# Masked context product of causal linear attention: two strips of 64 queries per head instead of four of 32

### What is the reference?

```python
h = _layernorm(x) * (1 + ca) + sa
q, k, v = split(h @ w_qkv.T + b_qkv)              # 16 heads of 32
q_prime, k_prime = elu(q) + 1, elu(k) + 1
kv_cumsum = cumsum(einsum('bhtd,bhte->bhtde', k_prime, v), axis=2)
context = einsum('bhtd,bhtde->bhte', q_prime, kv_cumsum)
norm = einsum('bhtd,bhtd->bht', q_prime, cumsum(k_prime, axis=2))
x = x + ga * ((context / (norm[..., None] + EPS)) @ w_out.T + b_out)
h = _layernorm(x) * (1 + cb) + sb
x = x + gb * ((silu(h @ w_gate.T) * (h @ w_up.T)) @ w_down.T)
```

### What was edited?

The strips of the masked scores that a matmul takes as weights are 64 queries wide instead of 32, and each head has two of them instead of four. The products, their sums and their order by head stay as they are; only `context_matmul` is touched.

```diff
                 at_col = (n % (H // 2)) * HV
-                for t in range(CH // HD):
-                    rows = slice(HD * t, HD * (t + 1))
+                for t in range(CH // (2 * HD)):
+                    rows = slice(2 * HD * t, 2 * HD * (t + 1))
                     last = pe.matmul(bank[u][rows, at_col:at_col + HV], masked[:, g, j, rows],
                                      v_rows[:, parity, c, n * HV:(n + 1) * HV], start=False,
                                      stop=(n % (H // 2) == H // 2 - 1), skip_group_check=True)
```

### What did one profiled run look like?

The page is one execution under the profiler, slowest core; times in us unless marked ns, Lnnn a source line. Parts: engine busy times, 40 slices in busy tenths (PEclk is TensorE's granted clock), DMA queues, the critical chain, the costliest instruction groups (busy, mean ns, idle before and its releaser), DMA issues.

```text
span 2266.1 us, 54214 instructions
## 1 busy us (share of the span) xinstructions
PE 2173.0 (96%) x23012; PEld 1876.5 (83%) x23012; DVE 1188.7 (52%) x2407; ACT 698.4 (31%) x1378; POOL 159.4 (7%) x180
## 2 busy tenths in 40 slices
PE   5999999999999999999999999999999999999998
PEld 4888888888888888888878888888888888888887
DVE  6766655665566565566663444434443444444443
ACT  4534333333333333343332222222222222222221
POOL 3210100011110101111010000000000000000000
PEclk9999999999999999999999999999999999999999
DMA  6221111111111111211151111001111001111101
GB/s 228 100 68 44 60 45 59 64 44 64 45 60 45 59 59 50 64 44 60 54 166 37 38 38 37 6 31 37 37 37 37 29 8 37 37 37 37 37 1 38
DMA packets 56641, 117.64 MB, mean 52 GB/s; under 512 B 4352, under 2 KB 4352, under 8 KB 56192
## 3 DMA queue, kind: packets, MB, share of 16 engines
q1 hardware_dynamic: 53840, 105.14, 14.1%
q0 software_dynamic: 2608, 9.44, 1.2%
HBM read 81.01 MB, written 33.56 MB: 51 GB/s over the span
## 4 chain that ended last, share of the span: by engine, by line
PE 93%; DVE 3%; issue 3%; ACT 0%; DMA 0%; POOL 0%; SPq 0%; DVEq 0%; ACTq 0%
PE bank L1259 31%; PE bank L1017 17%; PE bank L1268 15%; PE bank L1025 8%; PE bank L1092 8%; PE bank L1068 3%; PE bank L1048 3%; PE bank L1058 2%; PE bank L1034 1%; PE bank L1006 1%; PE bank L1087 1%; PE bank L1247 1%; PE bank L1078 1%; DVE qk L665 1%; DMA stage_m<-in_wmod_t 0%
## 5 line engine op out<-in xcount | busy, mean ns | idle before, releaser
L940 DVE TENSOR_TENSOR hid<-bank,sil 128x512 f32<-128x512 f32 x192 | 132.8, 692 | 584.8 <-ACT sil L608 584.8
L608 ACT ACTIVATE sil<-bank 128x512 f32<-128x512 f32 x192 | 114.8, 598 | 772.1 <-PE bank L1259 772.1
L1017 PE MATMUL bank<-hh,wqkv_h 128*128 128x256 f32 x1024 | 307.4, 300 | 5.8 <-DVE hl L660 4.3
L1017 PE MATMUL bank<-hl,wqkv_h 128*128 128x256 f32 x1024 | 299.5, 292 | 1.4 <-issue 1.4
L1259 PE MATMUL bank<-g_h,wg 128*128 128x512 f32 x768 | 300.5, 391 | 0.2 <-issue 0.2
L1268 PE MATMUL bank<-wd,hid_h 128*128 128x512 f32 x768 | 300.5, 391 | 0.2 <-DVE hid_l L945 0.2
L1017 PE MATMUL bank<-hh,wqkv_l 128*128 128x256 f32 x1024 | 299.2, 292 | 0.0
L1268 PE MATMUL bank<-wd,hid_l 128*128 128x512 f32 x768 | 299.0, 389 | 0.0
L1259 PE MATMUL bank<-g_h,wu 128*128 128x512 f32 x768 | 299.0, 389 | 0.0
L1259 PE MATMUL bank<-g_l,wg 128*128 128x512 f32 x768 | 298.9, 389 | 0.0
L1259 PE MATMUL bank<-g_l,wu 128*128 128x512 f32 x768 | 298.8, 389 | 0.0
(11 more groups left out here) (126 smaller groups left out, 3351.8 us busy)
## 6 DMA issues: line engine op xcount, KB each, us to landing
xb<-in_x SPq DMA_DIRECT2D x32, 512.0 KB, 4.6
xres<-in_x SPq DMA_DIRECT2D x64, 256.0 KB, 3.5
x_dram<-xres SPq DMA_DIRECT2D x64, 256.0 KB, 2.5
x1b<-x_dram SPq DMA_DIRECT2D x16, 1024.0 KB, 7.9
out_x<-y SPq DMA_DIRECT2D x15, 1024.0 KB, 5.2
piece<-in_w_ffn SPq DMA_DIRECT2D x32, 288.0 KB, 3.3
stage_m<-in_wmod_t SPq DMA_DIRECT2D x6, 1024.0 KB, 8.2
wg<-in_w_ffn POOLq DMA_DIRECT2D x1, 3072.0 KB, 15.0
```

What stands on the lines that cost most here:

```text
L608: act.activation(sil[:, k % 2], bank[4 + 2 * (k % 2)][:], ACT.Silu, scale=W_SCALE)\
L940: dve.tensor_tensor(hid[:, k % 2], bank[5 + 2 * (k % 2)][:], sil[:, k % 2], ALU.mult)\
L1017: last = pe.matmul((bank_b, bank_c)[g % 2][:, s * TB:(s + 1) * TB], ws[q][:, k, s * C + g * P:s * C + (g + 1) * P], hs[q][:, k], start=(r ...
```

### What were the times without the change?

| what | before |
|---|---|
| time, median of 3 runs | 2265.31 us (2263.19 to 2274.51) |
| time of the profiled execution, and its span | 2267.78 us, 2266.1 us |
| PE (matmul) busy | 2173.0 us, 96%, 23012 records |
| PEld (weight load) busy | 1876.5 us, 83%, 23012 records |
| DVE, ACT, POOL busy | 52%, 31%, 7% |
| chain that ended last | PE 93%, DVE 3%, issue 3% |
| share of L1068 (context) in that chain | 3% |
| share of L1078 (state) in that chain | 1% |
| mean granted TensorE clock | 0.985 |

### What was predicted before the run?

The prediction took TensorE to bound phase 1, waiting mostly for instructions that arrive late. From 2265 us it took off 13 us for the wait at L1078, streaming hardly moving, which gave 2252 us, range 2212 to 2268.

### What happened to the run time?

Run time stayed within half a per cent, up by 0.43%.

The changed kernel takes 2276.82 us (median of 20 runs, 2268.3 to 2289.12), the kernel before 2267.17 us (median of 20 runs): a ratio of 1.0043, 95% interval 1.003 to 1.0056. The change makes the kernel slower by about 10 us. The profiled execution of the changed kernel has a span of 2276.6 us against 2266.1 us.

What follows compares the result with a forecast made beforehand.

Steps and rivals of the forecast that it cites:

- the streaming would hardly move: In the contexts of phase 1: half as many matmuls, two at a time, each as long as before; most likely little change.
- strongest way to the other side: In the contexts: 64-column weight loads outlast the 33 streamed columns; 0.6 us x 64 = 38 us more, about 2290 us.
- the 20 us that the forecast itself allowed for longer contexts: Upper end of the allowance on the 77 us of context stretches, which ran from 12 us less to 20 us more.
- the wait at the state's update: Instruction wait at L1078, right behind a context of 256 instructions; halving those was to remove it, 13.3 us less.
- The waits behind the jump back: Two instruction waits per loop turn, at L1087 and L1048: 38 us, to stay if the loop is fetched anew every turn.
- The rival that the shorter loop is held: TensorE's phase 1 loop held like phase 2's: all 51 us of instruction waits go, about 2214 us; chance 0.3.
- The forecast's own count: Instructions in TensorE's phase 1 loop: roughly 2,370 before, 1,860 after the change.

### Why was the prediction wrong?

The forecast was 2252 us, in a range from 2212 to 2268; the changed kernel took 2276.82 us, 10 more than the 2267.17 before. A context, below, is the context of one chunk of 128 tokens: for each of 16 heads, the masked scores are loaded as weights, cut into strips of queries, and 33 columns of v are streamed through them. A turn is one turn of TensorE's loop over the attention, four chunks long.

**The main cause.** The changed kernel is slower because a record of a 64-query strip holds its strip nearly twice as long, 62 ns instead of 34, and only two strips work side by side where four did. So a context, from its first record to the next product, takes 1.99 us where it took 1.08. The spacing of a strip's own records follows its weight columns: 34 ns with 32, 62 ns with 64 and 109 ns with 128. With strips of 64, streaming 17 instead of 33 columns changed nothing (1.98 against 1.99 us a context). With two strips of 32 in place of two of 64, the same number of instructions and the other half of the queries left out, the spacing within a strip went back to 32 ns. So it is the width, and not the streamed columns, the number of strips in flight or a fixed floor per matmul. That the width acts through the loading of the weights is the reading that fits: the same 128 columns of weights per head and pass are loaded over two lanes instead of four. No run took the loads away from the matmuls. The Trainium skill, "TensorE: Matmul & The Clock Gate", section "LDWEIGHTS (loading the stationary operand)", gives a load as the columns divided by 1.2, in ns, which by estimate is 27, 53 and 107 for these widths. The measured spacings lie 2 to 9 ns above that, so the runs agree within that.

**The step that failed** was that the streaming would hardly move, "half as many matmuls, two at a time instead of four, each as long as before". The matmuls did run two at a time, but each held its strip for 62 ns instead of 34. The forecast thought in streamed columns, which had not changed, and left the weight columns, which had doubled, for its strongest way to the other side (about 2290 us, at a chance of 0.11 for all that is slower). There the mechanism was right and its size too small: 0.6 us a context was allowed for. From the start of the state's product to the end of the state's update, a chunk without a wait took 2.40 us before and 3.28 us after. That is 0.88 us a chunk, or 56 us over 64 chunks. The range was also narrower than its parts: the 20 us that the forecast itself allowed for longer contexts lead to 2272, past its end at 2268.

The trace of the kernel before held a price for the loads. The product with the state takes 128 weight columns at a time and streams 132 (operation, count, busy us, mean ns; then the chain's pieces of that product and of a projection that streams 512 columns):

```profile
L1058 PE MATMUL bank<-state,qk 128*128 128x132 f32 x136 | 18.1, 276 | 0.0
...
852.70 0.90 PE bank L1058 x8
...
865.33 5.69 PE bank L1025 x24
```

At 512 columns a record is 5.69 / 24 = 237 ns, so 132 columns should take 61; the state's product took 0.90 / 8 = 112 ns a record, about what a strip of 128 took later with 33 columns (109). By its weight columns that is 0.88 ns each, 56 ns for a strip of 64, and 64 records over two strips come to 1.8 us: an estimate that would have been near the measured 1.99.

**The step that held** was that fewer instructions shorten the waits for them, and the wait at the state's update vanished as forecast (13.3 us). This part was even under-forecast. The waits behind the jump back, which were to stay, fell from 38.0 to 26.2 us, and TensorE was less often at its lower clock (19.1 us lost in long projections before, 7.9 after). With two strips of 32 per head, half of the queries left out and as few instructions as in the changed kernel, all of this remained: 25.6 us of waits, 6.5 us lost to the clock, and 2213.98 us against 2260.94 before, on the same chip.

**The sum.** Per turn of the loop, the four chunks add 4 x 0.88 = 3.5 us, the waits give back (51.3 - 26.2) / 13 = 1.9 us and the clock (19.1 - 7.9) / 13 = 0.9 us, which leaves 0.7 us. The turns measure 72.13 us before and 72.76 after (mean of 12, between the waits in the scores): 0.63 us. Those 12 turns make 7.5 of the 10.6 us between the two profiled spans. The rest of the span, with the chunks outside the loop, takes 9.3 us more, and the first context starts 6.3 us earlier (at 56.4 us instead of 62.6). That earlier start was in no part of the forecast and hides more than a third of what the loss would otherwise be. It came with two strips per head in all three kernels profiled (55.9 to 56.4 us) and not with one strip of 128 (61.4); why is not shown.

**The rival that the shorter loop is held** like that of phase 2, with all waits gone, did not happen: 122 packets of instructions in 1000 us against 151. It was near, however. With one strip of 128 per head, 256 instructions per turn less again, there were 4 packets and no such wait. That kernel took 2397.19 us all the same, 96 us more than the changed one for its contexts and some 49 us more for a clock that fell more often. The Trainium skill, "Runtime: NRT & Kernel Launch", section "Instruction fetch mechanics", gives PE's instruction memory 2048 instructions. By the matmuls and weight loads alone a turn has 2272 before, 1760 after and 1504 with strips of 128; only the last was held. These counts leave out waits and register instructions, and the packets tell how many those are. Taking 512 instructions out of a turn took out two packets, so a packet brings 256. By the 10.9 and 8.9 packets per turn, a turn then has about 2790 instructions before and 2280 after, some 520 above the count both times. With 520 on top, the turn with strips of 128 comes to about 2020. These three are estimates, and they take it that all that is fetched belongs to the turn. The 2048 of the Trainium skill lies between the last two, so the runs agree with it. The forecast's own count, 2370 before and 1860 after, was too low by about 420, and so the shorter loop seemed nearer to being held than it was.

**What stays open.** Why the waits behind the jump became shorter as well is not shown; only that they follow the number of instructions and not the length of the context. That the shorter waits are what kept the clock up is not shown either: the two went together with two strips per head, but with one strip of 128 there was no such wait and the clock fell more often.

### What carries over to other kernels?

Before merging narrow strips of TensorE into wider ones, see whether the spacing of a strip's own records goes by its weight columns (here 0.85 to 1.06 ns each) or by what it streams. Where few columns are streamed, as the 33 here, the weight columns set the pace, and wider strips give up lanes that work side by side. A product in the same kernel with wide weights and few streamed columns has the price in its rows. Count instructions apart from work: taking 512 out of a loop that is fetched anew each turn was worth 25 us of waits and 11 us of clock here, but that pays only if the work that remains isn't slower. Look at the instruction queue's packets per turn to see whether a loop is held at all, and how many instructions a turn really has.

### What did the runs show of the hardware?

Halving the streamed columns from 33 to 17 left the spacing of records with two 64-wide strips at 31 ns. And TensorE's clock fell without a wait. In the kernel with strips of 128, whose PE has no issue wait in the loop, the output projection behind a context often ran 4.14 us instead of 2.77; two of these pieces of its chain:

```profile
804.75 2.77 PE bank L1092 x12
...
842.73 4.14 PE bank L1092 x12
```

PE's busy time and granted clock in the context ahead of the long one, and in the long one, from the windows view:

```profile
838.05:841.54 3.49, 3.49 (x39) 1.00 0.00 0
...
842.70:846.90 4.20, 4.20 (x15) 0.66 0.00 0
```

What the engine did before the fall was a context of 3.49 us at the full clock and the state's update, with PE busy all the time. It did not fall behind every context: in the first of the two pieces the clock stayed up. Over the loop (120 to 1100 us) this kernel's mean granted clock is 0.95, although PE is busy in all of it; in the changed kernel it is 0.99, with PE busy for 954 of the 980 us. The clock took back more (some 49 us in the long stretches) than the held loop gave (26 us of waits).
